# VectorE's order in an attention pass: the first self turn's low half ahead of the output magnitudes, and the self chain from step 7

**Profile.** How to read it: one execution, slowest core, us unless ns; L and a number is a source line. 1 busy time by engine, 2 the same in 40 slices (tenths; PEclk the granted TensorE clock), 3 DMA queues, 4 the chain that set the end, 5 groups by cost and what they waited for, 6 DMA issues and landing times. The chain is left out here.

```text
span 3438.1 us, 82240 instructions
## 1 busy us (share of the span) xinstructions
PE 2841.1 (83%) x27075; PEld 2080.8 (61%) x27075; DVE 2771.0 (81%) x7489; ACT 2335.0 (68%) x6380; POOL 1301.4 (38%) x1438
## 2 busy tenths in 40 slices
PE   0688888888888888888888888888888888888687
PEld 0466666666666666666666666666666666666354
DVE  6689987888878887888878887888878888886533
ACT  3577776777767776777767776777767777776132
POOL 3134433344433533344433433344433433444211
PEclk9899999999999999999999999999999999999898
DMA  5000001000010001000010001000010000000612
GB/s 210 32 13 15 18 28 37 13 15 28 21 34 10 18 28 37 18 10 28 21 34 15 13 28 37 18 10 28 21 34 18 15 23 24 18 18 20 194 64 80
DMA packets 83405, 115.51 MB, mean 34 GB/s; under 512 B 7329, under 2 KB 67617, under 8 KB 82209
## 3 DMA queue, kind: packets, MB, share of 16 engines
q1 hardware_dynamic: 81440, 105.86, 9.8%
q0 software_dynamic: 1536, 4.20, 0.4%
HBM read 83.54 MB, written 26.49 MB: 32 GB/s over the span
## 5 line engine op out<-in xcount | busy, mean ns | idle before, releaser
L1159 POOL TENSOR_TENSOR p_lo<-p_f,p_hi 128x512 f16<-128x512 f32 x448 | 555.8, 1241 | 1570.9 <-ACT p_hi L770 1569.5
L661 PE MATMUL o_ps<-v_hi,p_hi 128*128 128x129 f16 (+1 forms) x3840 | 711.1, 223 | 75.7 <-DVE p_lo L999 52.3
L663 PE MATMUL o_ps<-v_hi,p_lo 128*128 128x129 f16 (+1 forms) x3840 | 710.5, 222 | 0.0
L662 PE MATMUL o_ps<-v_lo,p_hi 128*128 128x128 f16 (+1 forms) x3840 | 708.6, 221 | 0.0
L769 ACT ACTIVATE p_f<-score 128x512 f32<-128x512 f32 (+1 forms) x960 | 577.2, 601 | 18.6 <-PE score L642 11.1
L770 ACT ACTIVATE p_hi<-score 128x512 f16<-128x512 f32 (+1 forms) x960 | 583.4, 608 | 0.0
L714 ACT ACTIVATE raw_k<-work 128x256 f32<-128x256 f32 (+1 forms) x448 | 165.0, 368 | 582.4 <-PE work L571 582.4
L571 PE MATMUL work<-wkv_hi,ctx_hi 128*128 128x256 f16 (+1 forms) x1664 | 461.7, 277 | 96.7 <-DVE selfT_lo L908 69.8
L921 DVE TENSOR_REDUCE mx<-work 128x1 f32<-128x834 f32 x512 | 509.0, 1014 | 5.2 <-PE work L591 5.1
L999 DVE TENSOR_TENSOR p_lo<-p_f,p_hi 128x512 f16<-128x512 f32 (+1 forms) x512 | 456.7, 892 | 48.3 <-ACT p_hi L770 33.4
L661 PEld LDWEIGHTS o_ps<-v_hi,p_hi 128*128 128x128 f16 (+1 forms) x3840 | 378.9, 99 | 135.5 <-DVE p_lo L999 63.6
(11 more groups left out here) (260 smaller groups left out, 6616.5 us busy)
## 6 DMA issues: line engine op xcount, KB each, us to landing
smooth<-inv_smooth SPq DMA_DIRECT2D x64, 256.0 KB, 3.5
piece<-in_w_experts SPq DMA_DIRECT2D x64, 216.0 KB, 3.1
w_split<-piece_hi SPq DMA_DIRECT2D x64, 108.0 KB, 2.8
w_split<-piece_lo SPq DMA_DIRECT2D x64, 108.0 KB, 3.1
ctx_in<-in_ctxT SPq DMA_DIRECT2D x8, 833.0 KB, 5.1
w_stage<-in_w_self SPq DMA_DIRECT2D x8, 768.0 KB, 7.2
ctx_in<-in_ctxT SPq DMA_DIRECT2D x8, 768.0 KB, 4.4
ew_hi<-w_split SPq DMA_DIRECT2D x1, 6048.0 KB, 25.1
```

Of the source, the lines that this page charges most:

```text
L661: nc.tensor.matmul(o, ph, v_hi[0:r, ap, k, :], start=first and j in (0, 3), stop=False, skip_group_check=True)
L662: nc.tensor.matmul(o[:, 0:D], ph, v_lo[0:r, ap, k, :], start=False, stop=False, skip_group_check=True)
L663: last = nc.tensor.matmul(o, pl, v_hi[0:r, ap, k, :], start=False, stop=final, skip_group_check=True)
L1159: nc.gpsimd.tensor_tensor(p_lo[0:r, m % RING, :], p_f[0:r, m % RING, :], p_hi[0:r, m % RING, :], ALU.subtract).then_inc(plo_pool, 1)
```

**Old kernel.**

| what | value |
|---|---|
| time, median of 3 runs | 3437.55 us (3430.42 to 3438.91) |
| the profiled execution, its own time / its span | 3439.83 us / 3438.1 us |
| mean granted clock of TensorE | 0.974 |
| PE / DVE / ACT / POOL busy | 83% / 81% / 68% / 38% |
| from one pass's KV6 to the next one's | 45.8, 45.5 and, for a magnitude pass, 47.5 us |
| PE waits for selfT_lo (L908) ahead of L571 | 69.8 us, 58 times |
| PE waits for p_lo (L999) ahead of L661 | 52.3 us, 56 times |
| L820 on the outputs (yo) / on the tokens (rq), median | 1266 ns / 427 ns |
| the seven instructions of the moments, pass at 1500 us | from 1527.95 to 1529.65 us |

**Computes.**

```python
ln_out = _ln(hidden_states, ln_w, ln_b)
q = _ln(_fp8_linear_pertensor(ln_out, wq, wq_scale, q_in_scale).reshape(b, s, g, hpg, d), qln_w, qln_b)
k = _ln(_fp8_linear_pertensor(ln_out, wk, wk_scale, k_in_scale).reshape(b, s, g, d), kln_w, kln_b)
v = _fp8_linear_pertensor(ln_out, wv, wv_scale, v_in_scale).reshape(b, s, g, d)
core = _gqa(q, k, v).reshape(b, s, nh * d)
qx = _ln(_fp8_linear_pertensor(ln_out, wqx, wqx_scale, qx_in_scale).reshape(b, s, g, hpg, d), qxln_w, qxln_b)
kx, vx = jnp.split(jnp.einsum('bsi,oi->bso', cond, w_kv_x), 2, axis=-1)
kx = _ln(kx.reshape(b, sc, g, d), kxln_w, kxln_b)
xout = _gqa(qx, kx, vx.reshape(b, sc, g, d)).reshape(b, s, nh * d)
cat = jnp.concatenate([core, xout], axis=-1)
catq = _div_clamp_fp8(cat, proj_smooth)      # clip, round to bf16, then to fp8 e4m3
return jnp.einsum('bsi,oi->bso', catq, wproj) * (proj_in_scale * proj_w_scale)
```

**Patch.** VectorE does the first job of step 0 (ST0, the low half of the first self turn) ahead of the magnitudes of the outputs, and the other job of the step (ST1) behind them. It makes the self chain ready at the end of SP1 (step 7) in place of KV2 (step 8), and takes 4, 4, 5 and 3 steps of it in steps 7 to 10, in place of 7, 5 and 2 in steps 8 to 10 and the rest in step 11.

```diff
-        SELF_CHAIN = {8: 7, 9: 5, 10: 2, 11: 99}
+        SELF_CHAIN = {7: 4, 8: 4, 9: 5, 10: 3, 11: 99}
...
                     if j == ST - 1:
                         last.then_inc(stat_step, 1)
+                        self.chain = self.norm_self()
                 elif kind == "KV":
...
-                    if j == 2:
-                        self.chain = self.norm_self()
...
                 for k, names in enumerate(steps):
-                    if k == 0 and attend and ot:
-                        if self.more and g - 1 in MAG_BODIES:
-                            self.dve.wait_ge(rq_done, (b + 1) * ST + (MAG_BODIES.index(g - 1) + 1))
-                        self.round_outputs(self.at - 1)
+                    first_job, names = names[:1], names[1:]
+                    if k == 0:
+                        for name in first_job:
+                            self.job(name, jobs)
+                        first_job = []
+                        if attend and ot:
+                            if self.more and g - 1 in MAG_BODIES:
+                                self.dve.wait_ge(rq_done, (b + 1) * ST + (MAG_BODIES.index(g - 1) + 1))
+                            self.round_outputs(self.at - 1)
                     if attend and k % 2 == 1:
                         self.low(k + 1)
...
-                    for name in names:
+                    for name in first_job + names:
                         self.job(name, jobs)
```

**Predicted.** It took each pass to be bound by TensorE and VectorE together. The new order at the turn nets about zero and the chain gains 11 + 16 = 27 us, 20 of them counted: 3417 us, range 3385 to 3448.

**Outcome.** The kernel now needs 4.6% more time.

The changed kernel takes 3592.68 us (3589.25 to 3593.77, three runs) against 3437.55 us: a ratio of 1.0455, 95% interval 1.043 to 1.048. It is 155 us slower, 2.4 us in each of 64 passes.

What follows compares the result with a forecast made beforehand.

Steps and rivals of the forecast that it cites:

- The first wait shrinks by 0.95 us: At the turn, TensorE's 1.22 us wait for slot 0 falls by about 0.95 us, as VectorE frees it earlier.
- VectorE idles 1.2 us, and the magnitudes' middle instruction falls to 0.43 us: At the turn, VectorE idles up to 1.2 us for ScalarE; L820 falls from 1.27 to about 0.43 us.
- The later sum delays the value products by 0.7 us: After the turn, taking the outputs waits for GpSimd's later sum, 1507.1 to 1507.8; next value products come 0.7 us later.
- That delay is absorbed: The p_lo at 1510.16, 1.51 us beside GpSimd's difference, would end at the same time if started later; change one nets zero.
- The strongest way to the slower side: The later sum's 0.7 us is not absorbed: 56 passes cost 39 us against 20 gained, 3457 us; slower had chance 0.18.
- Moving the moments to step 7 nets 27 us of gain: Steps 7 to 10: about 0.25 us in some 45 passes, 1 us in 16 magnitude passes; 27 us, 20 counted.

Runs made afterwards that it cites:

- the turn alone: Against the kernel before, only step 0's order moves: ST0, then the magnitudes, then ST1; self chain as before. 3524.02 us, ratio 1.0261.
- the chain alone: Against the kernel before, only the self chain moves: ready at the end of SP1, steps 4, 4, 5, 3 from step 7. 3479.40 us, ratio 1.0125.

**Why the prediction was wrong.**

The kernel was forecast 20 us faster, at 3417 us, and came out 155 us slower, at 3593 us, far outside the range of 3385 to 3448 us.

**The main cause.** Putting the first self turn's low half ahead of the magnitudes moves GpSimd's 2.12 us sum of the outputs onto VectorE's low half of the probabilities (p_lo) of tile 2. That p_lo reads two SBUF tensors and was held to 1.84 us, against 0.87 us before. Everything VectorE does next (the low half of KV6, step 1's projection, which frees a PSUM slot, then the outputs) is late by that. TensorE waits 1.57 us at KT0, the turn of the keys that needs the slot, and in 34 of 55 passes is granted half its clock, 1.2 GHz, behind it, which makes such a pass another 1.3 us longer. With this reordering alone the kernel took 3524 us, 88 us more than before. With the same reordering and the sum cut to an eighth it took 3438 us, 6 us above the old order with that same short sum (3432 us). So the sum's place accounts for nearly all of this part. The other part is the self chain's moments, which now stand ahead of maxima that free a PSUM slot for the outputs' transposes: with the chain's move alone the kernel took 3479 us, 44 us more than before.

The Trainium skill, in "SBUF — State Buffer", section "Who interferes with whom", says that a VectorE instruction with two SBUF inputs contends with a GpSimd instruction that reads SBUF, over a pair of ports that is an exclusive lock. By that rule, the trace agrees: the p_lo began at 1574.05, GpSimd's sum ended at 1575.34, and the p_lo ended at 1575.89, which leaves 0.55 us behind the sum, against 0.68 us for an undisturbed p_lo. The low halves of the self turn, which read PSUM, took 0.86 us beside the same sum, as before.

**The first wait shrinks by 0.95 us.** Right: 1.22 to 0.33 us.

**VectorE idles 1.2 us, and the magnitudes' middle instruction falls to 0.43 us.** Right on both: 1.25 us of idle time, and 427 ns in place of 1266 ns. The idle time by itself did not carry the loss: it stayed at 1.25 us with the same reordering and the sum cut to an eighth, which lost 6 us.

**The later sum delays the value products by 0.7 us, through the wait of the outputs for it.** This step was mis-sized and had the wrong cause. The products came 7.95 us behind the last outputs in place of 6.6 us, 1.35 us later. The outputs never waited for the sum itself (it was done at 1575.34, they began at 1576.01); they stood behind the p_lo that it held. The forecast moved the sum in time and put at nothing what it does to VectorE's p_lo at the new place, though a p_lo of 1.51 us beside GpSimd's difference was among its own rows. This is the step that failed first.

**That delay is absorbed, because the next p_lo comes free of GpSimd's difference, so the new order nets zero.** The gain came as forecast: the next p_lo fell from 1.51 to 0.69 us. It was too small for the delays, two of which had been left out. From the start of VectorE's taking of the last outputs to its low half that SP0, the projection of step 5, waits for is 14.0 us in a pass before (1500.87 to 1514.87) and 15.1 us in a pass after with the clock up (353.64 to 368.75). The idle time adds 1.25 us, the p_lo of tile 2 0.97 us, and an instruction of 7 elements that now meets GpSimd's p_lo 0.73 us; the magnitudes give back 0.84 us, the next p_lo 0.82 us and a wait that is gone 0.12 us. That leaves 1.2 us, near the 1.1 us seen. Where the clock was halved, VectorE also stood idle for TensorE's maxima (1.19 us in the pass shown), and the stretch took 16.4 us (1568.44 to 1584.81). KV6 to SP0 grew from 10.1 us to 12.1 us with the clock up and 13.4 us with it halved, which less 0.9 us of the first wait is 1.1 and 2.4 us lost. The strongest way to the slower side had this delay unabsorbed, but at 0.7 us a pass and 3457 us, without the held p_lo and without the clock.

**The clock was left out.** In the profiled executions the granted clock fell behind KT0's wait in 34 of 55 passes, and in none before. There the 128x512 matmuls took 0.63 us in place of 0.38 us. TensorE's busy time grew by 86 us on the same instructions; some 19 us of growth also came with the new order and the short sum, at the clock of before. In the pass shown the clock was at 0.50 behind waits of 0.67, 0.33 and 1.57 us, and at 1.00 in the same stretch before. The Trainium skill, in "TensorE: Matmul & The Clock Gate", section "Part 1: The HAM clock gate (the "warmup" mystery)", has two states, 1.2 and 2.4 GHz, that depend on how busy TensorE has lately been. The trace agrees in that these two levels are the ones seen here.

**Moving the moments to step 7 nets 27 us of gain.** Wrong in sign: the chain's move alone cost 44 us (3479 us). The forecast saw that the maxima of MX1, the job in whose slot the outputs' transposes are made next, would be late, and took 0.4 us or more off for it. TensorE's wait there was 1.0 to 1.9 us in ordinary passes and about 3 us in magnitude passes, 99.5 us in all against 5.8 us before, for 51 us of p_lo waits won. The moments were priced at 1.2 to 1.7 us; in a magnitude pass they took 3.6 us, as GpSimd's rounding of the tokens held one of them for 2.10 us. The forecast also counted 16 magnitude passes where there are 14. With the same moments put behind MX1's maxima the kernel took 3428 us, 0.31% less than before: the early chain was worth something, in another place.

**The sum.** 88 us for the turn and 44 us for the chain make 132 us. The other 23 us belong to neither alone, and the clock is the likeliest cause, though that is not shown. An estimate from the mean granted clocks of all executions (twice the missing share, times the time) puts TensorE at half clock for some 316 us in the full change, 236 us with the turn alone, 184 us with the chain alone and 179 us before. The full change then has some 75 us more of it than its parts add up to, which at half speed costs at most 37 us. What decides in which of the passes the clock falls behind the same wait was not settled.

**What to carry to other kernels.**

When an instruction of GpSimd moves, lay its whole span over VectorE's instructions at the new place, and price each one of a kind that the trace shows held (here those with two SBUF inputs, and TENSOR_SCALAR ones) as ending a little behind GpSimd's. Count a delay as absorbed only when every lengthening up to the next awaited point has been added up beside the gain. Work moved ahead of an instruction that frees a shared slot delays TensorE: 1.7 us of moments cost it a wait of 1.04 us in an ordinary pass. Put behind that instruction, the same work left the kernel 0.31% faster, though in magnitude passes the next user of a slot then waited 2.10 us.

**What the runs showed of the hardware.**

- A VectorE instruction of 10 elements in each partition, 0.16 us by itself, took 2.10 and 2.14 us beside a GpSimd instruction of 2.15 and 2.23 us, and ended within 0.05 us of it. Its price was the other engine's remaining time, though it is so small.
- The three magnitude instructions on 128x1024 of 16-bit data took 2.1 us in the old order and 1.3 us in the new one. The middle one, 1.27 us in place of 0.43 us, had begun in the old order while GpSimd's p_lo was running (1502.10 to 1503.48).
- Behind much the same waits (0.67, 0.33 and 1.57 us in most passes) TensorE's granted clock fell to 0.50 in 34 of 55 passes of one execution and stayed at 1.00 in 19. A pass in which it fell was some 1.3 us longer.
